# Layer 3's input statistics split: batch 0 between the adds of layer 2's output, the other 12 columns after them

## The edit

Stage 4's norm is worked in two parts, columns 0 to 3 (batch 0) and columns 4 to 15. `variances(4, 0)` is issued by VectorE after batch 0's adds and stats, and batch 0's shift after the adds of batch 1. The 12 other columns' `variances` come where all 16 were, and their shift before the first maximum of tile 1. GpSimd makes two powers. ScalarE waits for the first shift at the start and for the second one before it normalises tile 4. TensorE's fills there are 12 in place of 22, and start once 12 adds are counted in place of 28.

```diff
-PARTS = [[(0, T)] if stage % 2 == 0 else [(0, T - TPB), (T - TPB, T)] for stage in range(8)]
+PARTS = [[(0, TPB), (TPB, T)] if stage == 4 else [(0, T)] if stage % 2 == 0 else [(0, T - TPB), (T - TPB, T)] for stage in range(8)]
...
+        def shifts_before(l):
+
+            return sum(len(PARTS[2 * m]) for m in range(l))
...
                 if l == 2:
-                    pe.wait_ge(x_acc, 2 * T - TPB)
-                fill({2: 22, 3: 6}.get(l, 0), 7)
+                    pe.wait_ge(x_acc, 3 * TPB)
+                fill({2: 12, 3: 6}.get(l, 0), 7)
                 transpose_x(0, 0)
...
-                act.wait_ge(shift_ready, l + 1)
+                act.wait_ge(shift_ready, shifts_before(l) + 1)
                 x_norm(0, 0)
...
+                        if l == 2 and hf == 0 and isinstance(t, int) and t == TPB - 2:
+                            act.wait_ge(shift_ready, shifts_before(l) + 2)
                         if hf == 0 and not (isinstance(t, int) and t >= T - 2):
                             x_norm(t + 2, ph % 2)
...
                 powers(2 * l, 0)
+                if l == 2:
+                    powers(4, 1)
...
+            def shifts(l, part):
+
+                a, z = PARTS[2 * l][part]
+                dve.wait_ge(pow_ready, PART0[2 * l] + part + 1)
+                v.scalar_tensor_tensor(out=SM[:, 4, a:z], in0=SM[:, 0, a:z], scalar=-1.0, in1=SM[:, 10, a:z],
+                                       op0=ALU.mult, op1=ALU.mult).then_inc(shift_ready, 1)
+
             def deviations(l):
 
+                if l == 2:
+                    variances(4, 1)
+                    return
                 variances(2 * l, 0)
-                dve.wait_ge(pow_ready, PART0[2 * l] + 1)
-
-                v.scalar_tensor_tensor(out=SM[:, 4, :], in0=SM[:, 0, :], scalar=-1.0, in1=SM[:, 10, :],
-                                       op0=ALU.mult, op1=ALU.mult).then_inc(shift_ready, 1)
+                shifts(l, 0)
...
+                        if l == 2 and isinstance(t, int) and t == 1 and hf == 0:
+                            shifts(2, 1)
                         largest(t, ph, hf)
...
                         dve.wait_ge(x_acc, a0 + (2 * b + k + 1) * TPB)
+                    if l == 1 and b == 1:
+                        shifts(2, 0)
                     if l == 1:
                         for t in range(b * TPB, (b + 1) * TPB):
                             stats(t)
+                    if l == 1 and b == 0:
+                        variances(4, 0)
```

## The computation

```python
def _layernorm(x, axis=-1, eps=1e-05):
    m = jnp.mean(x, axis=axis, keepdims=True)
    v = jnp.var(x, axis=axis, keepdims=True)
    return (x - m) / jnp.sqrt(v + eps)
...
    x = x + _L1_ffn_ref(_layernorm(x, axis=-1), L1_ffn_Wr, ...)
    x = x + _L2_xattn_ref(_layernorm(x, axis=-1), ctx_768, mask_BxS2_bf1, L2_xattn_g_norm, ...)
...
    def _L2_xattn_ref(x, context, mask, ...):     # 16 heads of 64, 77 keys and a null key
        x = layer_norm(x, g_norm)
        q = x @ Wq
        ...                                       # masked softmax over 78 keys, times v
        return layer_norm(out @ Wout, g_out)
```

## Where the time went without the edit

| | |
|---|---|
| median of 3 executions | 1004.17 us (1001.79 to 1006.32) |
| profiled execution | 1002.66 us, span 1000.5 us |
| busy: PE / PEld / DVE / ACT / POOL | 86% / 68% / 59% / 44% / 39% |
| chain that ended last, by engine | PE 56%, DVE 13%, issue 13%, POOL 7%, ACT 5%, DMA 3% |
| granted TensorE clock, mean | 0.93 of full speed |

### One profiled run, no edit

One profiled execution on the slowest core, in us unless ns is written; L12 is line 12 of the kernel. 1 busy time (PEld: TensorE's weight loads), 2 busy tenths in 40 slices (PEclk: granted clock), 3 DMA queues, 4 the chain that ended last, 5 costly groups with the idle time before them and its releaser, 6 DMA issues.

```text
span 1000.5 us, 16997 instructions
## 1 busy us (share of the span) xinstructions
PE 859.6 (86%) x5351; PEld 679.9 (68%) x5351; DVE 588.6 (59%) x1483; ACT 443.6 (44%) x1053; POOL 389.8 (39%) x386
## 2 busy tenths in 40 slices
PE   5999999999988987689969887789999995599991
PEld 2678886799976774346837666657857774299991
DVE  3158886345527867202179999643459986555544
ACT  3665553666636534313525544222356652044430
POOL 2424443011112364726724444430244441467751
PEclk9799998999999975889979999899999998699996
DMA  9520000000004000114240000000020005131114
GB/s 304 177 85 1 0 1 1 1 0 0 1 1 158 1 1 14 50 57 152 79 132 1 0 0 1 1 1 1 0 96 1 1 2 137 21 35 32 45 39 138
DMA packets 32282, 44.13 MB, mean 44 GB/s; under 512 B 3826, under 2 KB 24596, under 8 KB 31458
## 3 DMA queue, kind: packets, MB, share of 16 engines
q1 hardware_dynamic: 27618, 35.38, 11.1%
q0 software_dynamic: 4608, 8.02, 3.4%
HBM read 29.61 MB, written 15.25 MB: 45 GB/s over the span
## 4 chain that ended last, share of the span: by engine, by line
PE 56%; DVE 13%; issue 13%; POOL 7%; ACT 5%; DMA 3%; DVEq 0%; SPq 0%; POOLq 0%; ACTq 0%
PE PS L638 7%; PE PS L930 5%; PE PS L609 4%; PE PS L560 3%; PE PS L784 3%; PE PS L485 3%; POOL slots L1441 3%; PE PS L618 3%; PE PS L526 2%; POOL PR L1338 2%; PE PS L865 2%; PE PS L913 2%; PE PS L914 2%; PE PS L763 2%; PE PS L764 2%
## 5 line engine op out<-in xcount | busy, mean ns | idle before, releaser
L1338 POOL TENSOR_TENSOR PR<-PR,RI 128x616 f32<-128x616 f32 (+1 forms) x112 | 136.8, 1221 | 238.9 <-DVE RI L1596 238.9
L638 PE MATMUL PS<-VW,PT 128*128 128x128 f32 (+5 forms) x1120 | 152.2, 283 | 27.6 <-DVE ST L1552 18.0
L638 PEld LDWEIGHTS PS<-VW,PT 128*128 128x128 f32 (+2 forms) x1120 | 134.8, 192 | 48.9 <-issue 18.7
L1073 ACT ACTIVATE PT<-PS 128x512 f32<-128x512 f32 x112 | 66.8, 596 | 141.1 <-PE PS L623 141.1
L1568 DVE TENSOR_REDUCE MX<-PS 128x8 f32<-128x616 f32 (+1 forms) x112 | 88.9, 794 | 64.4 <-PE PS L609 57.0
L1929 DVE TENSOR_TENSOR HS<-PS,GS 128x384 f32<-128x384 f32 (+2 forms) x80 | 42.4, 530 | 99.9 <-ACT GS L1207 99.7
L609 PE MATMUL PS<-G,XTB 128*128 (+3 forms) x320 | 98.4, 430 | 0.0
L1585 DVE TENSOR_REDUCE RS<-PR 128x8 f32<-128x616 f32 (+1 forms) x112 | 88.7, 792 | 10.8 <-ACT PR L1081 7.1
L1081 ACT ACTIVATE PR<-PR 128x616 f32<-128x616 f32 (+1 forms) x112 | 81.0, 723 | 22.9 <-DVE PR L1579 17.8
L609 PEld LDWEIGHTS PS<-G,XTB 128*128 128x128 f32 x320 | 54.8, 190 | 39.3 <-issue 38.2
L485 PE MATMUL PS<-FILL 128*128 128x512 bf16 x209 | 61.3, 441 | 20.7 <-POOL PACE L1438 9.1
(11 more groups left out here) (258 smaller groups left out, 1869.7 us busy)
## 6 DMA issues: line engine op xcount, KB each, us to landing
made<-XS SPq DMA_DIRECT2D x2, 2048.0 KB, 20.4
AW<-in_aw SPq DMA_DIRECT2D x2, 2048.0 KB, 7.9
RW<-made SPq DMA_DIRECT2D x16, 256.0 KB, 5.1
WS<-in_ew SPq DMA_DIRECT2D x8, 384.0 KB, 3.2
WK<-in_ew SPq DMA_DIRECT2D x3, 768.0 KB, 5.9
WG<-in_ew SPq DMA_DIRECT2D x3, 768.0 KB, 9.7
slots<-XS SPq DMA_DIRECT2D x1, 2064.0 KB, 14.1
XS<-slots SPq DMA_DIRECT2D x8, 258.0 KB, 2.9
```

The source lines that it names most:

```text
L638: op = mm(acc, PT[0:m, c, :], VW[0:m, batch_of(t), hf * 5 + c, :], start=(hf == 0 and c == 0), stop=end)
L1073: A(PT[:, 0:4, :], PS[:, 4, :].rearrange("p (c n) -> p c n", n=P), ACT.Copy).then_inc(pte_ready, 1)
L1338: g.tensor_tensor(p, p, RI[:, q, :].unsqueeze(2).to_broadcast([P, 8, KEYS[l]]), ALU.mult).then_inc(prob_ready, 1)
```

## A guess before measuring

VectorE was taken as last to be done where the change acts, and as the bound after it. Waits of 5.9 us go, 2.1 us come, net 3.9 us: 1004.17 - 3.9 = 1000.3 us, range 996.3 to 1004.3.

## On the chip

Run time stayed within half a per cent, down by 0.48%.

The changed kernel takes 999.45 us (median of 19 executions, 993.98 to 1002.73); the kernel before takes 1004.17 us over its 19 (999.93 to 1007.7). The ratio is 0.9952, with a 95% interval of 0.9935 to 0.9969: by the ratio 4.8 us less, between 3.1 and 6.5. The profiled execution took 995.4 us, with a span of 993.6 us. "The stretch" is the time from the start of that add to the start of VectorE's first maximum.

The account below looks back on a forecast made before the run.

Parts of the forecast that it names:

- Net gain in the stretch: VectorE ahead of its first maximum: two waits, 5.9 us, go; two short stretches, 2.1 us, come; net 3.9 us.
- The power of batch 0 hides behind batch 1's adds: GpSimd's four-column power (1.0 us) hides behind batch 1's adds (2.30 us), so the shift is ready near 508.1.
- The power and the shift of the other 12 columns: The 12-column power on GpSimd and the second shift hide behind tile 0's two halves.
- TensorE's fills (matmuls whose result is not used) out of the way in time: TensorE's 12 fills start about 506.8, end near 511.8 even at half clock; first scores are there by 516.
- VectorE is the bound after the change: VectorE's adds and stats end at 515.3, the 12-column chain takes 1.9, the first maximum can start at 517.2.
- The strongest way to the other side: TensorE's clock rises later or halves for some 6 us; first tiles' matmuls take twice as long, costing 4 to 6 us: 1005.
- Nearly all of it reaches the end: Attention is paced by the chain through VectorE, so nearly all of 3.9 us should reach the end: 1000.3 us.
- the 0.5% that was given the largest chance: Whole kernel time: within 0.5% given 0.60, faster by over 0.5% 0.32, slower 0.08.

## Review

### Why the prediction was right: VectorE lost two waits, and its own work became the bound

The main cause: before the change VectorE stood idle for 5.9 us between the last statistics and the first maximum of the third layer's attention, 3.05 us for GpSimd's 16-column power and 2.84 us for the normalisation, transposition and scores behind it. After it that idle time is zero, against 1.9 us more of work between the adds: the chain (nine small VectorE operations that make the variances) and the shift of batch 0. The stretch from the first add of batch 0 to the first maximum fell from 20.78 to 16.45 us, 4.33 us, and the time fell by 4.8 us (3.1 to 6.5).

- **Net gain in the stretch, forecast 3.9 us: measured 4.33.** The two waits of 5.9 us less 2.1 us would be 3.8; 3.9 is the difference of the forecast start of the first maximum, 517.2, to 521.14, in which the old shift of 0.17 us goes too. What came in was put at 2.1 us (batch 0's chain 1.9, shift 0.2) and measured 1.9: the last statistics end 14.65 us after the first add in place of 12.80, with batch 0's adds themselves 0.04 us shorter. What went out was, with that shift, put at 6.1 us and measured 6.18: from the start of the last chain to the first maximum 1.76 us (513.79 - 512.03) in place of 7.94 (521.14 - 513.20).
- **The power of batch 0 hides behind batch 1's adds: it did.** It ran from 502.63 to 503.72 us, under adds from 502.47 to 504.78, and the shift came at 504.81 with no wait. The power and the shift of the other 12 columns hid behind tile 0's two halves, as forecast: the power ended at 516.22, and the shift at 518.03 waited for nothing. ScalarE's first tile started 7.7 us after the first add in place of 18.0.
- **TensorE's fills (matmuls whose result is not used) out of the way in time: yes, with 3.6 us to spare.** Their end was forecast for half clock throughout. The clock came up sooner (mean 0.60 from 503 to 507 us, 0.98 from 507 to 513). Before the change TensorE had been idle for 8.82 us ahead of the fills and the clock was low from 507.2 to 517.4 us (mean 0.52); after it the idle time was 4.76 us and the clock was at 0.50 from 503.8 to 507.2. The transposition began at 508.02 and the first scores ended near 510.2, while VectorE was busy with adds and statistics until 513.79.
- **VectorE is the bound after the change: shown by taking away.** Batch 0's adds took 2.50 to 2.75 us in the six profiles, so the first maximum is counted from their end here: 13.95 us in the changed kernel. With eight of the nine operations of the second chain left out (the 12 columns keep old values), it came at 12.27, 1.68 us sooner; the kernel took 998.58 us, ratio 0.9934 (0.991 to 0.9958), so that it is not resolved whether this reaches the end. With 22 fills in place of 12, started as early, it came at 13.95 too, and the kernel took 997.02 us, ratio 0.9941 (0.992 to 0.9962).
- **What the prediction did not price: neither half gains by itself.** The new fills on the statistics of before took 1003.9 us, a ratio of 1.0000 (0.9981 to 1.0018); the wait for the power was still there, and the stretch was 22.39 us. The split statistics with the fills of before took 1003.45 us, 1.0007 (0.998 to 1.0034): the first two tiles were normalised by 503.9 us, TensorE took the first up at 514.5 behind its fills, VectorE waited 4.84 us for the scores, and the stretch was 21.53 us. Each half alone lengthens the stretch of 20.78 us and neither shows a gain in time; together they take 4.33 us off the stretch and 4.8 us off the time.
- **The strongest way to the other side, a clock that falls back while TensorE waits for VectorE, did not come about in the changed kernel, but did with the fills alone.** The stretch of some 6 us at half clock that it names is as long as the one of the earlier trace rows, 0.50 from 511 to 517 us. In the changed kernel the clock was at 0.50 for the first 3.1 us of the fills (504.12 to 507.2 us), while VectorE still had two batches of adds to do; then TensorE waited 2.50 us before tile 1's scores and the granted clock stayed at 1.00 from 513 to 519 us. With the fills alone changed, 12 in place of 22, it was idle 11.15 us before the first tile (504.54 to 515.69 us), the granted clock was 1.00 at the start of that gap and 0.50 from 507.2 to 520.4 us, and the first four score matmuls took 2.44 us at 0.50 against 1.29 at 1.00, 1.9 times as long. From the first transposition on the low clock lasted 4.7 us. The cost of 4 to 6 us was the author's estimate, and no run shows it: the stretch grew by 1.6 us there and the time stayed the same, 1.0000 (0.9981 to 1.0018). Why the clock fell in the one gap and not in the other is not shown.
- **Nearly all of it reaches the end: agrees, not exact.** The timed gain covers 4.3 us well, but its interval of 3.4 us can't tell 3.9 from 4.8. The single profiled pair can't either: 3.0 of its 6.9 us stand ahead of the first add, in code that is the same, and from the first maximum to the end it took 479.4 us before and 479.8 after. The forecast range, 996.3 to 1004.3 us, holds the time of the kernel before too, so the time alone tests the mechanism little; the stretch and its two waits do. The ratio of 0.9952 lies just within the 0.5% that was given the largest chance, and its interval reaches beyond it.

The chain costs VectorE nearly the same on few columns as on many: from its first start to its last end it took 1.89 us on 16 columns, 1.84 on 12 and 1.77 on 4, so cutting it in two nearly doubles its cost on VectorE, 3.61 us in place of 1.89. GpSimd's power grows with its columns, 2.93, 2.27 and 1.09 us on 16, 12 and 4.

### What to carry to other kernels

When a chain of small operations crosses engines ahead of a stage, and only its first tile is needed to begin, work out that tile's part alone and put it between pieces of work that the waiting engine has anyway; the rest can follow while the stage has begun. Then look at every engine that the freed result meets: here TensorE stood behind fills timed for the old start, and the split showed no gain until they began earlier. These fills had to be done early enough that the first result was there when VectorE was free to take it (with the old start it waited 4.84 us), and with no gap behind them like the 11.15 us of the run with the fills alone, after which the first four score matmuls took 2.44 us at a granted clock of 0.50 against 1.29. With the early start 12 or 22 of them made no difference to VectorE's first maximum; 12 with the late start was not run, nor was a kernel without these fills.

### What the runs showed of the hardware

- A GpSimd power did not hold back VectorE's adds that read two SBUF operands, nor did the power wait for them. In the changed kernel the eight adds of batch 1, with the power beside them from 502.63 to 503.72 us, took 2.31 us, against 2.30 us before the change with no GpSimd work beside them. The power started 0.08 us after the chain's last operation, and took 1.09 us, where the shortest four-column power of the whole span took 1.01.
- The granted clock differs between executions where the code is the same. In the profiled execution without the second chain, two windows at the start of the last layer's attention had 0.53 and 0.62, where four of the other five profiled kernels had 1.00 and that with the split alone had 0.72 in the first of them. That attention took 90.1 us from its first to its last maximum, 87.1 with the split alone, and 85.5 in the other four. What set off the drop is not shown. Such a drop is as large as the effect studied here, which is why the stretch is a better measure of it than one span. Below are the two windows without the second chain, and the same two of the changed kernel:

```profile
729.00:735.00 6.00, 5.63 (x16) 1.75 (x14) 3.92 (x6) 2.06 (x4) 0.45 (x1) 0.53 0.30 124
735.00:741.00 6.00, 6.00 (x20) 2.40 (x21) 3.09 (x6) 1.85 (x4) 1.98 (x2) 0.62 0.00 0
```

```profile
727.10:733.10 6.00, 5.63 (x28) 2.30 (x29) 5.13 (x8) 3.30 (x6) 1.22 (x1) 1.00 0.30 124
733.10:739.10 6.00, 5.95 (x39) 3.77 (x40) 5.57 (x11) 3.27 (x8) 2.43 (x2) 1.00 0.00 0
```
